# Two transformer layers with experts: an earlier front for attention, and unread transposes on TensorE

### What is the reference?

```
xn = layernorm(x)
x  = x + attention0(xn) + experts0(xn)     # 16 heads of width 8, 64 experts, top 3
xn = layernorm(x)
x  = x + rwkv(xn) + experts1(xn)           # a scan over time, 8 experts, top 2
```

### What was edited?

Seven edits, all in the prologue and the first tiles:

- VectorE: the late sum of chunk 2 and the low keys of chunk 1 go ahead of the copy of chunk 0's turned keys, the late sum of chunk 3 ahead of the copy of chunk 1's.
- Chunk 0's turned queries are copied to QT by ScalarE, behind `high_queries(1)`, and no longer by VectorE.
- TensorE turns chunk 0's keys and queries straight behind the chunk loop, ahead of the late weights, and chunk 1's keys behind them.
- VectorE's copy of chunk 1's turned queries (`next_queries`) goes behind the comparison of indices.
- `warm(bank, n)` issues n transposes of the identity into a PSUM bank that nothing reads before it is written anew: 24 ahead of the first turning of XN, 6 ahead of the first turning of HN, 6 behind the turning of XN for chunk 1, 10 behind the late weights, 16 behind the turning of chunk 1's keys.

```diff
+            def queries_cols():
+                act.wait_ge(s["qt_ps"], 1)
+                a.activation(QT[:, :, 0:BLK], S[:, 2:4].rearrange("p b n -> p (b n)").bitcast(F16).rearrange("p (g n) -> p g n", g=NHG),
+                             ACT.Copy).then_inc(s["qt_sb"], 1)
...
             high_queries(1)
+            queries_cols()
             act.wait_ge(s["late_sq"], NC - EARLY)
...
             projected(3)
+            late_sums(2)
+            low_keys(1)
             keys_cols(0)
-            low_keys(1)
-            queries_cols(0)
-            late_sums(2)
+            late_sums(3)
             keys_cols(1)
-            late_sums(3)
...
             link(last)
-            next_queries()
             v.tensor_tensor(GE[:], MX[:, :, 0:TOPK], MX[:, :, 0:1].to_broadcast([P, NT, TOPK]), ALU.subtract
...
             link(last)
+            next_queries()
             link(v.tensor_tensor(MH[:], EQ[:, 0], EQ[:, 1], ALU.add))
...
+            def warm(bank, n):
+
+                for i in range(n):
+                    tr(ps[bank][:, 0:P], ident[:], ident[:])
+
             pe.wait_ge(s["const_ready"], 1)
+            warm(7, 24)
             turn_xn(0)
...
             last.then_inc(s["wt_ps"], 1)
+            warm(7, 6)
             turn_hn(0)
             turn_xn(1)
+            warm(7, 6)
             pe.wait_ge(s["wt_sb"], 2)
...
+            def turn_halves(src, bank, done):
+                cols = src.rearrange("p (t g j) w d -> p t g (j w d)", t=CH, g=NHG)
+                for g in range(NHG):
+                    dst = S[:, bank + g // 2].bitcast(F16).rearrange("p (g t n) -> p g t n", g=2, t=CH)
+                    for t in range(CH):
+                        last = tr(dst[:, g % 2, t, :], cols[:, t, g, :], ident16[:])
+                last.then_inc(s[done], 1)
+
+            pe.wait_ge(s["const_ready"], 3)
+            pe.wait_ge(s["ht_sb"], NC)
+            pe.wait_ge(s["xnt_sb"], NC)
+            pe.wait_ge(s["hi_k"], 1)
+            pe.wait_ge(s["lo_k"], 1)
+            turn_halves(KSs[0], 0, "kt_ps")
+            pe.wait_ge(s["hi_q"], 1)
+            pe.wait_ge(s["lo_q"], 1)
+            turn_halves(QSs[0], 2, "qt_ps")
             pe.wait_ge(s["w1_in"], 16 * 5)
             pe.wait_ge(s["qkv_sb"], 2 * NC)
...
+            warm(6, 10)
+            pe.wait_ge(s["hi_k"], 2)
+            pe.wait_ge(s["lo_k"], 2)
+            pe.wait_ge(s["kt_sb"], 1)
+            turn_halves(KSs[1], 0, "kt_ps")
+            warm(6, 16)
```

More of the change, by code:

```diff
@@ L729, in projected @@
                                 gate_b[:].unsqueeze(1).to_broadcast([P, CH, E0]), ALU.add).then_inc(s["lg_sb"], 1)
[L731 to L735, removed]
             def keys_cols(c):
-                split_cols(c, KT, 0, "kt_ps", "kt_sb")
-            def queries_cols(c):
-                split_cols(c, QT, 2, "qt_ps", "qt_sb")
+                dve.wait_ge(s["kt_ps"], c + 1)
+                v.tensor_copy(KT[:, :, BLK * c:BLK * c + BLK], S[:, 0:2].rearrange("p b n -> p (b n)").bitcast(F16)
+                              .rearrange("p (g n) -> p g n", g=NHG)).then_inc(s["kt_sb"], 1)
             def next_queries():
```

### Where does the old version spend its time?

The page is one execution under the profiler, slowest core; times in us unless marked ns, Lnnn a source line. Parts: engine busy times, 40 slices in busy tenths (PEclk is TensorE's granted clock), DMA queues, the critical chain, the costliest instruction groups (busy, mean ns, idle before and its releaser), DMA issues.

```text
span 530.6 us, 11403 instructions
## 1 busy us (share of the span) xinstructions
PE 488.2 (92%) x4633; PEld 264.9 (50%) x4634; DVE 301.7 (57%) x791; ACT 373.5 (70%) x463; POOL 145.0 (27%) x133
## 2 busy tenths in 40 slices
PE   2974999999999999999998999999899999999996
PEld 1772323343464465464454232323366767776775
DVE  6689779734333533532521116158846993995895
ACT  3764888876889789878888999889734635543641
POOL 4069000110232032033000255515560647300120
PEclk9996799999999999999998999999999999999999
DMA  5200000193488787887641611100100020000000
GB/s 147 80 2 0 1 2 2 48 305 116 119 236 278 244 250 260 258 262 240 204 142 58 194 33 34 36 7 16 32 16 1 15 51 15 22 1 0 22 0 21
DMA packets 38542, 50.01 MB, mean 94 GB/s; under 512 B 3581, under 2 KB 20250, under 8 KB 38490
## 3 DMA queue, kind: packets, MB, share of 16 engines
q1 hardware_dynamic: 35524, 43.84, 25.5%
q0 software_dynamic: 2560, 5.25, 5.0%
q10 hardware_dynamic: 406, 0.20, 0.1%
HBM read 45.07 MB, written 4.19 MB: 93 GB/s over the span
## 4 chain that ended last, share of the span: by engine, by line
PE 49%; ACT 17%; DVE 6%; issue 5%; DVEq 0%
ACT region_b L558 11%; PE bank L1348 11%; PE bank L1605 9%; PE scores L1596 9%; PE scores L1334 5%; PE bank L1394 4%; PE bank L1382 3%; ACT xn L564 2%; PE bank L1404 2%; PE bank L1465 2%; DVE region_a L1069 2%; ACT L558 2%; ACT L564 2%; DVE base L1080 1%; PE bank L1359 1%
## 5 line engine op out<-in xcount | busy, mean ns | idle before, releaser
L558 ACT ACTIVATE region_b<-scores 128x1024 f32<-128x1024 f32 x256 | 242.4, 1046 | 51.6 <-PE scores L1334 51.4
L1348 PE MATMUL bank<-region_b 128*16 128x256 f32 x2048 | 149.2, 391 | 0.0
L1334 PE MATMUL scores<-region_b 32*128 32x512 f16 x512 | 83.5, 392 | 18.3 <-ACT region_b L558 15.8
L620 ACT ACTIVATE region_b<-scores,small_cols 128x512 f32<-128x512 f32 x64 | 43.5, 685 | 48.6 <-PE scores L1596 48.6
L388 POOL DMA_INDIRECT region_a<-xn_rows,slot_token x32 | 32.5, 1015 | 164.9 <-DVE h_rows L910 108.1
L1348 PEld LDWEIGHTS bank<-region_b 128*16 128x16 f32 x2048 | 42.0, 96 | 57.8 <-issue 42.4
L1605 PEld LDWEIGHTS bank<-region_a,region_b 128*128 128x128 f32 x512 | 62.0, 192 | 15.1 <-issue 15.0
L1334 PEld LDWEIGHTS scores<-region_b 32*128 32x128 f16 x512 | 20.9, 91 | 97.1 <-ACT region_b L558 71.3
L1605 PE MATMUL bank<-region_a,region_b 128*128 128x128 f32 x512 | 62.5, 276 | 0.0
L1596 PE MATMUL scores<-x_rows,region_a 128*128 128x512 f32 x128 | 60.8, 597 | 0.0
L1080 DVE SCALAR_TENSOR_TENSOR base<-bank,g,base 128x128 f32<-128x128 f32 x128 | 36.0, 343 | 25.8 <-PE bank L1605 25.5
(11 more groups left out here) (240 smaller groups left out, 559.8 us busy)
## 6 DMA issues: line engine op xcount, KB each, us to landing
region_a<-in_L_ffn_w SPq DMA_DIRECT2D x64, 512.0 KB, 5.5
region_a<-in_L_ffn_b SPq DMA_DIRECT2D x17, 128.0 KB, 7.0
slot_out<-slots_io SPq DMA_DIRECT2D x8, 256.0 KB, 7.6
region_a<-in_L_attn_x SPq DMA_DIRECT2D x4, 256.0 KB, 4.5
xn_rows<-xn SPq DMA_DIRECT2D x1, 1024.0 KB, 5.1
region_a<-in_L_ffn_W SPq DMA_DIRECT2D x1, 1024.0 KB, 6.3
out<-base SPq DMA_DIRECT2D x4, 256.0 KB, 2.3
region_a<-xn_rows,slot_token POOLq DMA_INDIRECT x32, 3.6
```

The source lines that it names most:

```text
L558: a.activation(PR[:, n % PBUF, 2 * h:2 * h + 2, :], S[:, 2 * h:2 * h + 2, :], ACT.Exp, scale=SCALE).then_inc(s["exp_done"], 1)
L620: a.activation(HS[:, e % 2, k], ps[2 * (e % 2) + k][:], ACT.Relu, bias=COL[:, HC1 * e + k:HC1 * e + k + 1]).then_inc(s["relu_done"], 1)
L1334: last = mm(S[:, j], KT[head, hg, keys], QT[head, hg, BLK * c:BLK * c + BLK], start=True, stop=True)
L1348: last = mm(AV[32 * j:32 * j + VW, cols], VA[:, tile, HG * (g % NHG) + j, :], PR[:, st % PBUF, j, cols], start=(st == 0 and half == 0), st ...
```

### How fast was the old version?

| | |
|---|---|
| runs shown (median, lowest, highest) | 529.93, 527.74, 531.07 us |
| profiled execution, its own time | 532.37 us |
| its span, first to last instruction | 530.6 us |
| mean granted TensorE clock | 0.977 of full speed |
| busy: TensorE matmul, ScalarE, VectorE, POOL | 488.2, 373.5, 301.7, 145.0 us |
| 256 attention exponentials (line 558) | 242.4 us busy, 51.6 us idle ahead of them |

### Did it help?

New time over old: 0.9926, so faster.

The change runs in 525.12 us (median of 22 runs, 520.98 to 528.55); the kernel before, over 22 runs, in 527.79 (527.04 to 533.93). The ratio is 0.9926 with a 95% interval of 0.9902 to 0.9951: faster, by 0.5 to 1.0%. The time lies in the range and the sign is right; the gain is under the 1% that the forecast put a little above even.

A forecast was written before the change was run, and what follows sets the result against it. The prologue's first 60 us decide: TensorE late at its low clock, then VectorE and ScalarE chains. First exponential 5.5 us plus tiles 0 to 3 0.5 make 6.0; 529.93 - 6.0 = 523.9 us, range 521.5 to 528.0.

The forecast's parts named there:

- a little above even: Whole kernel: the chance of being faster by over 1% (5.3 us) was put at 0.54.
- Unread transposes at the start: The 24 ahead of turning XN: 6.5 us at most, costing nothing unless they begin after 2.4 us.
- the rival that went the same way: Transposes do not bring the clock up: first exponential at 50.7, 0.4 us slower, 530.3 us; chance 0.06.
- Stage 1: Prologue up to 38.6 us: clock at 2.4 GHz from 15.8, VectorE done with chunk 3 at 36.7, 1.9 us gained.
- the chain from 15.8 to 25.4: TensorE's queries, keys, turnings, values and logits of chunks 0 and 1, durations added, ending at 25.4 us.
- Stage 2: Prologue from 38.6 to 50.3 us: first exponential at 44.8, 5.5 us earlier than 50.30.
- The queries' copy: ScalarE's copy of chunk 0's turned queries: 1.9 us, from 39.2 to 41.1, hidden.
- The join: Ahead of the first exponential: VectorE allows scores at 43.3, ScalarE ready at 44.0, TensorE's 16 fillers last at 44.4.
- Tiles 0 to 3: First eight exponentials: 2.2 us of stall from the low clock; 0.5 us gain taken, between nothing and 1.9.
- the low end: Tiles 0 to 3 at the low clock: the 2.2 us of stall stay, nothing gained.
- Stage 4 follows as a whole: From 59.9 us on: the rest follows the first exponentials as a whole, the old trace shifted by 6 us.
- 8.4 us of slack: Tile 9: VectorE had the mask at 65.75, 8.4 us ahead of the counts, so moving next_queries costs nothing.

The follow-up runs named there:

- the run with fillers in tile 0: The change plus 15 unread transposes between the scores of tile 0: 523.86 us, ratio 0.9912.
- Without the 24: The change, fillers added in tile 0 and later waits, 26 and 6 around chunk 1's keys, late lengths behind tile 8's copy, starting 24 dropped: 521.46 us, 0.9876.
- order only: The change with all 62 unread transposes left out, the new order kept: 526.19 us, ratio 0.9929.
- fillers in later waits: The run with fillers in tile 0, plus unread transposes in three later waits of TensorE: 521.85 us, ratio 0.9866.
- queries' copy on VectorE: The change with the copy of chunk 0's turned queries back on VectorE, ahead of the late sum of chunk 3: 524.87 us, ratio 0.9906.
- the front's 36 only: The change without the 26 late unread transposes around chunk 1's keys: 522.61 us, ratio 0.9911.

### Why was the prediction right, and where it was off?

*Unread transposes at the start* ("they cost nothing"): right, and no gain from them was found either. The stretch of 1.59 to 5.94 holds transposes alone. They took 0.18 us each (4.35/24), between the 0.25 of six at the low clock (1.49 us at 10.98) and the 0.12 of the sixteen (1.92); a window of 0.4 us has 4 of them at work up to 4.0 and 6 from 4.8 on. So they do bring the clock up, which the granted clock of 0.69 at 8 us, a fall, bears out. In this profile it fell again before the first real transpose; in six of the nine others with the 24, four transposes took 0.66 to 0.72 us at 8.8 to 9.0, so there it held that far. The Trainium skill, "TensorE: Matmul & The Clock Gate", Part 4, says that the high clock does not engage for transposes; this trace does not agree, and the rival that went the same way fell.

*Stage 1* (1.9 us): 2.7 measured. The clock was up at 15.9 as argued, though in four of the other profiles with these fillers it came only at 16.2 to 16.8, and the queries and keys took 2.06 to 2.39 us. Two profiles without the front's fillers put the fillers' part at 1.7 to 2.0, near the 1.9; the rest is the late rise in the one execution before. In the sum, the mis-sized term is the chain from 15.8 to 25.4, in which durations of neighbouring groups were added although they overlap: the logits came at 24.78.

*Stage 2* (first exponential 5.5 us earlier): 7.2. Of the 1.7 more, 0.8 are stage 1's. The rest are mainly the fillers, 1.92 us (0.12 each) for 2.4, and VectorE's three instructions up to the copy of chunk 0's keys, 3.86 us for 4.2 (low keys of 1.67 instead of 1.77, and neighbours that overlap). The queries' copy was put at 1.9 and took 1.88, hidden as said. The join was met: fillers and scores last, ScalarE 0.22 us ahead.

*Tiles 0 to 3* (0.5 us): -0.14. The fall at 45.7 made the low end come true, and the run with fillers in tile 0 showed that the clock is the cause.

*"Stage 4 follows as a whole"* is the step that did not hold. It holds in the profile up to 425.76, then one fall of the clock took 1.65 us back. The prediction took a shift of one execution for a shift of the time. The execution that it read took 532.37 us at a mean clock of 0.977, 4.6 us above the median of 22 runs (527.79; the runs under 529 us taken beside the experiments all stand at 0.986), so it lost more to the clock than most. The gain is 2.7 us by the medians and 3.9 by the ratio (0.74% of 527.79). Between the lowest of 22 runs each, 527.04 and 520.98, it is 6.1 us, about the 6.0 forecast, but those are two single runs. The working had set 8.4 us of slack for VectorE at the counts; the nearer limit was its copy at tile 8, where it had 2.64 us before, and which bound as soon as the stall of tiles 0 to 3 was gone:

```profile
71.34 0.69 DVE L817 COPY av_out<-bank 128x512 f32<-128x512 f32 x1 [2.64 <-PE bank L1348]
```

*The number.* That 523.9 lies 1.2 us from 525.12 is in part luck. The forecast started from 529.93, the median of three runs, and 22 runs have 527.79; from there a gain of 6.0 would give 521.8. Within the profile, too, the errors offset each other: 1.7 us too little in front, 0.6 too much in tiles 0 to 3, and 1.65 for the fall that it did not have make 6.0 forecast and 5.5 measured.

Of the split of causes this is shown: the new order alone gives 0.9929, and its front is 4.6 us earlier; fillers without it give 0.3 us in front and no gain that the runs can tell (0.9979, 0.9948 to 1.001). Within the order no single part is shown to carry the time: with the queries' copy back on VectorE, the late weights first or VectorE's old order, each by itself, the ratio is no worse than the change's. Which falls come in an execution of the kernel before near its median was not seen; its one profile is of the 532.37 us.

### What carries over to other kernels?

Where TensorE's clock falls in waits, look at several executions before a gain read from one profile is put on the median: one fall cost 1.65 us here, about half of the measured gain. Fillers paid here where TensorE idles ahead of work that is on the path: in tile 0 they took a stall of 2.2 us away, and in three later waits they went with 521.85 us for 523.86. They cost where they stand ahead of the work that the next engine waits for and run at the low clock: sixteen in 3.10 us put the first exponential at 44.70 instead of 43.06. After moving a front, ask again which engine has the least slack at the first meeting point: here VectorE's copy at tile 8, not the counts.

### What did the runs show of the hardware?

The granted-clock row reads 1.00 before its first change, whatever the rate was. Before, eight matmuls took 3.75 us at 15.88 under a row of 1.00. Without the 24 the row stays at 1.00 up to 516 us, though four transposes took 1.09 us at 9.39 and 0.66 at 13.12. A mean clock counts such a stretch as full speed.

VectorE's short cast took 0.18 us and its three compares 3.50 before, when POOL's additions were over (the last ended at 53.72):

```profile
57.04 0.18 DVE L843 CAST top_if<-top_i 128x48 f32<-128x48 uint32 x1
57.25 3.50 DVE L845 TENSOR_TENSOR region_a<-iota_e,top_if 128x1024 bf16<-128x1024 f32 x3
```

In the change they took 1.28 and 4.50, with POOL's additions beside them:

```profile
45.59 4.95 POOL L379 TENSOR_TENSOR base<-base,out_b 128x512 f32<-128x512 f32 x4
...
48.08 1.28 DVE L840 CAST top_if<-top_i 128x48 f32<-128x48 uint32 x1
...
49.39 4.50 DVE L842 TENSOR_TENSOR region_a<-iota_e,top_if 128x1024 bf16<-128x1024 f32 x3
```

The cast lasts about as long as one of POOL's four additions (4.95/4 = 1.24 us), and of the compares only the first is long, 2.23 us against 1.21 for the second; POOL ended at 50.54, within that first one. Other runs moved POOL's end: in four (order only, fillers in later waits, queries' copy on VectorE, the front's 36 only) it lies just ahead of the compares, and there the compares take 3.50 and the cast, still beside POOL, 1.28 to 1.29. In all fourteen profiles cast and compares are long where they overlap with POOL's additions and short where they do not. These 2.1 us stand ahead of VectorE's copy at tile 8. No run moved POOL's additions themselves.
